# Attention context from recomputed, transposed scores instead of transposed probabilities

## The edit

The bytes are no longer stored. The softmax stage works on 19 tiles of 128 rows an image (12 of the first 128 queries of a head, 6 of two heads' next 64, one of all heads' last 4), and at its end turns each row's maximum and the logarithm of its sum into an additive term of its query, split in three bf16 parts and stored. The context stage computes the scores once more with keys on partitions and queries along the free dimension. Q is scaled and split in two bf16 parts, TensorE adds both products in PSUM, adds and subtracts 1.5 * 2^23 by matmuls of one row (which rounds), and adds the three parts of each query's term. One exponential on ScalarE then writes 16-bit integers, which VectorE casts to bf16 for the products with V. There are no transposes in the stage. The context has 192 rows in place of 3 x 128 with gaps, so the projection takes two matmuls per output in place of three. V is stored in the layout that the 128-row tiles need. In the embedding, the split of the turned layer norm reads PSUM in place of its copy. Semaphores are handed back at the end of each phase. The diff, cut to its core:

```diff
+                    nc.scalar.copy(lnT1[:, par, :], ps_l[:, 0, :]).then_inc(lnT_half, 1)
                     nc.scalar.activation(t2_top[:], ps_l[:, 1, :], ACT.Copy, scale=lower[:])
-                    nc.scalar.copy(lnT1[:, par, :], ps_l[:, 0, :])
...
+                    dve.wait_ge(lnT_half, g + 1)
+                    nc.vector.tensor_tensor(t1_lo[:, par, :], ps_l[:, 0, :], t1_hi[:, par, :].bitcast(F32), ALU.subtract)
                     dve.wait_ge(lnT_ready, g + 1)
-                    nc.vector.tensor_tensor(t1_lo[:, par, :], lnT1[:, par, :], t1_hi[:, par, :].bitcast(F32), ALU.subtract)
-                    nc.vector.tensor_tensor(t2[:, par, :], lnT2[:, par, :], t2_top[:].bitcast(F32),
+                    nc.vector.tensor_tensor(t2[:, par, :], ps_l[:, 1, :], t2_top[:].bitcast(F32),
...
+                    v = d["v"].rearrange("(n s) e -> n s e", s=S)[bass.ds(b, 1)].rearrange("a s e -> (a s) e")
+                    sp.dma_start(vf[:, par, 0:D], v[0:128]).then_inc(v_loaded[par], 16)
+                    for half in range(2):
+                        sp.dma_start(vf[64 * half:64 * half + 64, par, D:2 * D], v[128:192]).then_inc(v_loaded[par], 16)
+                    for i in range(2):
+                        for at, n, to, e in ((32 * i, 64, 2 * D, 64 * i), (32 * i + 16, 32, 2 * D + 64, 128 + 32 * i)):
+                            sp.dma_start(vf[at:at + 16, par, to:to + n],
+                                         v[192:S, e:e + n].rearrange("(o t) e -> o t e", o=1).broadcast_to(
+                                             [J, 4, n])).then_inc(v_loaded[par], 16)
...
+                    for k in range(3):
+                        u = 3 * b + k
+                        ps = ps_s[:, (par + k) % 2]
                         pe.wait_ge(n_ready, freed(u))
-                        score_matmuls(nc, pe, ps_s[:, (par + g) % 2], qki[:, par, :], g).then_inc(scores_ready, 1)
+                        if k == 0:
+                            for h in range(8):
+                                mm = head(ps, 2 * (h % J) + h // J, par, h, 0, 128, 0)
+                        elif k == 1:
+                            for h in range(8, 12):
+                                head(ps, 2 * (h - 8), par, h, 0, 128, 0)
+                            for h in range(8):
+                                mm = head(ps, 2 * (h // 2) + 1, par, h, 128, 64, 64 * (h % 2))
+                        else:
+                            for h in range(8, 12):
+                                head(ps, 2 * (h // 2 - J), par, h, 128, 64, 64 * (h % 2))
+                            pe.wait_ge(tails_ready, done(b))
+                            for i, g in enumerate((0, 1, 2, 0)):
+                                mm = nc.tensor.matmul(ps[32 * i:32 * i + 32, 2, 0:S], tails[:, par, g, :],
...
+                nc.scalar.activation(shift[:], rowsum[:], ACT.Ln).then_inc(logs_ready, 1)
+                for bank, to, cols, part in placed():
+                    act.wait_ge(shift_turned, bank + 1)
+                    nc.scalar.copy(left[(slice(0, B),) + to], turned(ps_s[:, bank // 4, bank % 4].rearrange("p (c r) -> p c r", r=128),
+                                                    cols, part)).then_inc(rows_high, 1)
...
+                nc.vector.scalar_tensor_tensor(out=shift[:], in0=shift[:], scalar=p.col("t2"), in1=max16[:],
+                                               op0=ALU.mult, op1=ALU.subtract).then_inc(shift_ready, 1)
+                dve.wait_ge(rows_high, 14)
+                for piece in range(3):
+                    nc.vector.tensor_copy(rows[:, :, 1, piece, 0, :], left[:, :, 2, :])
+                    nc.vector.tensor_copy(rows[:, :, 2, piece, 1, :], left[:, :, 0, :])
+                    nc.vector.tensor_copy(rows[:, :, 3, piece, 1, :], left[:, :, 1, :])
+                    step(nc.vector.tensor_copy(rows[:, :, 0, piece], left[:, :, 0:2, :]))
+                    if piece < 2:
+                        nc.vector.tensor_tensor(left[:, :, 0:2, :], left[:, :, 0:2, :], rows[:, :, 0, piece], ALU.subtract)
+                        step(nc.vector.tensor_tensor(left[:, :, 2, :], left[:, :, 2, :], rows[:, :, 1, piece, 0, :], ALU.subtract))
+                dve.sem_inc(rows_ready, 1)
...
+    MAGIC = 1.5 * 2.0 ** 23
...
-                    nc.scalar.activation(ex[:, g, :], n[:, par, g, :], ACT.Exp,
-                                         scale=p.col("neg_s_unit", 1, P)).then_inc(exp_ready, 1)
...
+                    nc.scalar.activation(at16[:, g % 2, 0:COLS_OF[g]].rearrange("p (i s) -> p i s", s=w),
+                                         ps_s[:, g % 2, 0:COLS_OF[g] // w, 0:w], ACT.Exp,
+                                         scale=p.col("s_unit")).then_inc(exp_ready, 1)
...
+                def add_scores(ps, h, par, first, n, at, tile, start):
+
+                    g, j = divmod(h, J)
+                    for q, mine in ((q_first, slice(32 * j, 32 * j + DH)), (q_rest, slice(32 * j, 32 * j + 32))):
+                        nc.tensor.matmul(ps[at:at + n, tile * S:(tile + 1) * S],
+                                         qk[mine, par, (G + g) * S + first:(G + g) * S + first + n],
+                                         q[mine, par, g * S:(g + 1) * S], start=(start and q is q_first), stop=False)
+
+                def round_scores(ps, j, n, at, width):
+
+                    for what in (plus, minus):
+                        nc.tensor.matmul(ps[at:at + n, 0:width], what[32 * j:32 * j + 1, 0:n],
+                                         ones[32 * j:32 * j + 1, 0:width], start=False, stop=False)
+
+                def bank_of_two(ps, j, par):
+
+                    add_scores(ps, j, par, 0, 128, 0, 0, True)
+                    add_scores(ps, j + 4, par, 0, 128, 0, 1, False)
+                    round_scores(ps, j, 128, 0, 2 * S)
+                    return nc.tensor.matmul(ps[:, 0:2 * S], ones[32 * j:32 * j + 3, 0:128], beta[32 * j:32 * j + 3, par, :],
+                                            start=False, stop=True)
+
+                def bank_of_third(ps, j, par):
+
+                    add_scores(ps, j + 8, par, 0, 128, 0, 0, True)
+                    add_scores(ps, j, par, 128, 64, 0, 1, False)
+                    add_scores(ps, j + 4, par, 128, 64, 64, 1, False)
+                    round_scores(ps, j, 128, 0, 2 * S)
+                    return nc.tensor.matmul(ps[:, 0:2 * S], choose[32 * j:32 * j + 12, :], beta[32 * j:32 * j + 12, par, :],
+                                            start=False, stop=True)
+
+                def bank_of_rests(ps, heads, par):
+
+                    for at, h in zip((0, 64), heads):
+                        add_scores(ps, h, par, 128, 64, at, 0, True)
+                        round_scores(ps, h % J, 64, at, S)
+                        mine = slice(32 * (h % J), 32 * (h % J) + 12)
+                        mm = nc.tensor.matmul(ps[at:at + 64, 0:S], choose[mine, 0:64], beta[mine, par, 0:S],
+                                              start=False, stop=True)
+                    return mm
+
+                def bank_of_tails(ps, par):
+                    for q, last in ((q_first, tails_first), (q_rest, tails)):
+                        for g in range(G):
+                            nc.tensor.matmul(ps[:, 0:S], last[:, par, g, :], q[:, par, g * S:(g + 1) * S],
+                                             start=(q is q_first and g == 0), stop=False)
+                    round_scores(ps, 0, 128, 0, S)
+                    for i in range(2):
+                        mm = nc.tensor.matmul(ps[:, 0:S], own[:, i, :], beta[:, par, i * S:(i + 1) * S],
+                                              start=False, stop=(i == 1))
+                    return mm
+
+                def scores(b, par, g):
+                    u, ps = 4 * b + g, ps_s[:, g % 2]
                     if g == 0:
-                        pe.wait_ge(vi_loaded[par], landed(b, par))
-                        pe.wait_ge(cx_copied, freed(b))
-                    if g == 2:
-                        pe.wait_ge(atT_by_act, b + 1)
+                        pe.wait_ge(parts_ready, done(b))
+                        pe.wait_ge(beta_loaded[par], 4 * landed(b, par))
+                    pe.wait_ge(exp_ready, u + 1)
+                    if g == 0:
+                        for j in range(3):
+                            mm = bank_of_two(ps[:, j], j, par)
+                    elif g == 1:
+                        bank_of_two(ps[:, 0], 3, par)
+                        for j in range(2):
+                            mm = bank_of_third(ps[:, 1 + j], j, par)
+                    elif g == 2:
+                        for j in range(2):
+                            mm = bank_of_third(ps[:, j], 2 + j, par)
                     else:
-                        pe.wait_ge(atT_by_dve, 2 * b + g + 1)
-                    for m in range(2):
-                        for j in range(J):
-                            h = J * g + j
```

(115 more changed lines are left out.)

485 lines of the change are left out of this document (273 added, 212 removed).

## The computation

```python
def fake_quant(x):          # symmetric, one scale for the whole tensor
    scale = jnp.maximum(jnp.max(jnp.abs(x)), 1e-08) / 127
    return jnp.clip(jnp.round(x / scale), -127, 127) * scale

qkv = jnp.einsum('bsd,ed->bse', x, fake_quant(w_in))
q, k, v = (fake_quant(to_heads(t)) for t in jnp.split(qkv, 3, axis=-1))
scores = fake_quant(jnp.einsum('bhqd,bhkd->bhqk', q, k) / jnp.sqrt(16.0))
attn = fake_quant(jax.nn.softmax(scores, -1))
ctx = fake_quant(jnp.einsum('bhqk,bhkd->bhqd', attn, v))   # heads joined to D
y = jnp.einsum('bsd,ed->bse', ctx, fake_quant(w_out))
```

## Where the time went without the edit

| what | us |
|---|---|
| median of 3 runs | 5341.8 |
| the profiled execution's own time | 5349.13 |
| its span | 5347.3 |
| busy: TensorE, VectorE, ScalarE, GpSimd | 2864.4, 4630.6, 3883.5, 1412.0 |
| softmax stage, first to last byte tile (L939) and exponential | about 1473 to 2953 |
| context stage, first product with V to last context store | 2994 to 3895 |
| projection stage, first scaling to last matmul | 3901 to 4144 |

### Its profile

The page is one execution under the profiler, slowest core; times in us unless marked ns, Lnnn a source line. Parts: engine busy times, 40 slices in busy tenths (PEclk is TensorE's granted clock), DMA queues, the critical chain, the costliest instruction groups (busy, mean ns, idle before and its releaser), DMA issues. The chain is left out here.

```text
span 5347.3 us, 103946 instructions
## 1 busy us (share of the span) xinstructions
PE 2864.4 (54%) x25499; PEld 2214.4 (41%) x25499; DVE 4630.6 (87%) x7957; ACT 3883.5 (73%) x9714; POOL 1412.0 (26%) x2822
## 2 busy tenths in 40 slices
PE   5777774444411111111111588888866005999998
PEld 5777773111100000000000466666644004888888
DVE  5777777999999999999999899999944997888884
ACT  4655554555499999999999699999966774566563
POOL 4555552111100000000000466666600002333330
PEclk9998886555555555555555555555555557999998
DMA  4666666888722222222222244444478773222221
GB/s 174 217 221 216 211 219 164 194 193 194 178 64 65 68 66 65 66 65 67 65 68 64 90 128 129 129 128 130 131 210 234 205 210 105 71 78 72 71 80 47
DMA packets 413047, 688.54 MB, mean 129 GB/s; under 512 B 41184, under 2 KB 264544, under 8 KB 406496
## 3 DMA queue, kind: packets, MB, share of 16 engines
q1 hardware_dynamic: 405936, 610.80, 39.8%
q10 hardware_dynamic: 7056, 77.07, 3.9%
HBM read 377.64 MB, written 310.08 MB: 129 GB/s over the span
## 5 line engine op out<-in xcount | busy, mean ns | idle before, releaser
L901 ACT ACTIVATE ex<-n_out,sc 98x196 f32<-98x196 uint8 x3072 | 1361.1, 444 | 103.2 <-DVE n_out L939 103.2
L626 PE MATMUL ps_s<-qki_in 16*98 16x196 bf16 x3072 | 218.0, 380 | 1263.4 <-DVE n_out L939 1254.1
L939 DVE SCALAR_TENSOR_TENSOR n_out<-ps_s,sc,max 98x1568 uint8<-98x1568 f32 x384 | 710.8, 1851 | 13.7
L1083 PE MATMUL ps_at<-identb,at 98*98 98x98 bf16 x6144 | 602.2, 285 | 184.9 <-DVE at L995 134.9
L927 DVE TENSOR_REDUCE rowmax<-ps_s 98x8 f32<-98x1568 f32 x384 | 683.5, 1780 | 3.2 <-PE ps_s L626 3.2
L1083 PEld LDWEIGHTS ps_at<-identb,at 98*98 98x98 bf16 x6144 | 540.4, 198 | 322.2 <-DVE at L995 272.8
L626 PEld LDWEIGHTS ps_s<-qki_in 16*98 16x98 bf16 x3072 | 94.8, 173 | 1386.6 <-DVE n_out L939 1369.6
L1037 ACT ACTIVATE c_ex<-n_in,sc 98x1568 f32<-98x1568 uint8 x384 | 601.1, 1603 | 33.5 <-DMA n_in<-scratch_n 30.8
L995 DVE TENSOR_SCALAR at<-c_ex,rowsum 98x196 bf16<-98x196 f32 x1920 | 609.2, 380 | 5.4 <-ACT c_ex L1037 5.4
L901 ACT ACTIVATION_READ_ACCUMULATOR ex<-n_out,sc (+1 forms) x3072 | 571.8, 186 | 0.0
L995 POOL TENSOR_SCALAR at<-c_ex,af_now 98x196 bf16<-98x196 f32 x1152 | 485.6, 432 | 0.0
(11 more groups left out here) (248 smaller groups left out, 8204.1 us busy)
## 6 DMA issues: line engine op xcount, KB each, us to landing
xp<-in_x ACTq DMA_DIRECT2D x49, 1536.0 KB, 6.3
scratch_n<-n_out SPq DMA_DIRECT2D x128, 450.2 KB
n_in<-scratch_n SPq DMA_DIRECT2D x128, 450.2 KB
scratch_qk<-qk SPq DMA_DIRECT2D x49, 768.0 KB, 3.7
qkf<-scratch_qk SPq DMA_DIRECT2D x512, 73.5 KB, 3.0
scratch_qki<-qki_out SPq DMA_DIRECT2D x128, 294.0 KB, 2.6
qki_in<-scratch_qki SPq DMA_DIRECT2D x128, 294.0 KB, 2.8
scratch_ctx<-cx SPq DMA_DIRECT2D x128, 294.0 KB, 2.9
```

Of the source, the lines that this page charges most:

```text
L626: mm = nc.tensor.matmul(ps[:, 2 * j + c, 0:S], qki[32 * j:32 * j + DH, g * S + c * P:g * S + (c + 1) * P], qki[32 * j:32 * j + DH, (G + g) ...
L901: ins = nc.scalar.activation(ex[:, (par + g) % 2, k * S:(k + 1) * S], n[:, par, g, k * S:(k + 1) * S], ACT.Exp, scale=p.col("neg_s_unit", ...
L939: nc.vector.scalar_tensor_tensor(out=n[:, par, g, :].rearrange("p (n s) -> p n s", s=S), in0=ps_s[:, slot, :, 0:S], scalar=p.col("neg_s_f" ...
L1083: mm = nc.tensor.transpose(ps_t[:, slot, j // 2, o:o + P], at[:, g, 2 * j + c, m * P:(m + 1) * P], p.identb[0:P, 0:P])
```

## Measured

The edit cost 26.5% of the run time.

The changed kernel took 6765.56 us (median of 3 runs, 6762.91 to 6766.09) against 5341.8: a ratio of 1.2654, 95% interval 1.2623 to 1.2685. The profiled execution's span is 6761.1 us, 1413.8 more than before.

A forecast was written before the change was run, and what follows sets the result against it. The prediction took TensorE in the context stage as the bound, at full clock, and summed 5,342 + 420 (context) - 200 (softmax) + 50 (scores) - 55 (projection) + 30 (constants and starts) to 5,590 us, likely between 5,420 and 6,900.

The forecast's parts named there:

- The direction and the bound: Whole kernel: slower, chance 0.90; TensorE bounds the context stage at either clock, with 23,128 columns per image.
- The clock: Context stage: TensorE's gapless stream gets the full 2.4 GHz rather than 1.2 GHz, held likelier at 6 to 4.
- The low-clock branch: Context stage at 1.2 GHz: 20.7 us per image, +1,750 us over 128 images; held less likely, 6 to 4 against.
- the whole low-clock sum: Whole kernel if the context stage runs at 1.2 GHz: about 6,900 us.
- The full-clock branch: Context stage at 2.4 GHz: 10.3 us per image, +420 us over 128 images; held likelier, 6 to 4.
- V's added small loads: Scores stage: more small loads of V cost +50 us.
- Embedding: Embedding stage: about nothing changes.
- Softmax: Softmax stage, bound by VectorE: -260 us from fewer tiles, 60 given back by its tail, -200 us net.
- the passes: Softmax stage: two full passes and one of three eighths replace three, -260 us.
- the new tail: End of softmax stage: logarithm, turning, splitting, a 4.8 MB store and a load before the next stage give back 60 us.
- constants and starts: Separate term of the sum for constants and starts: +30 us.
- Projection: Projection stage, 80% on DMA: loading half the context saves 55 us.

## Afterwards

### Why the prediction was wrong

**The direction and the bound were right.** The prediction said that the context stage decides, that TensorE would bound it with 23,128 columns of scores, rounding and shifts an image, and that the kernel would be slower at either clock. It was 1424 us slower (1.2654). Of that, the context stage is +1153 us: 16.0 us an image in place of 7.02, with TensorE busy all of it. This is the main cause. Without the rounding matmuls (and so without rounding) the kernel took 6114 us, 652 less; TensorE's share of the work sets the stage. (The column count is right, though the prediction spoke of twelve banks: there are eleven.)

**The clock was the step that failed.** The prediction took it for likelier, 6 to 4, that a stream without gaps is granted 2.4 GHz, and so put its figure at 5,590 us. The stage stayed at a granted clock of 0.50 for all of its 2053 us, though TensorE was busy in 2,052 of 2,054. With the same matmuls, in the same order, on all 128 rows of the array instead of 1 to 32 (its output then means nothing), the clock was 1.00 and the kernel took 6209 us, 557 less. With only the rounding and shift matmuls on all rows, their added rows holding zero weights, and the same output, it was 1.00 in most of the stage and 0.98 over all of it. So the low clock went with how few rows the stream addressed, which the prediction had named and weighed too lightly. In both runs the banks also lay side by side less; issuing the banks in turn had more matmuls side by side and stayed at 0.50, but no run separates the rows of one matmul from how many run at once. The Trainium skill, page "TensorE: Matmul & The Clock Gate", section "Part 1: The HAM clock gate", has the clock follow how busy the engine has been; by that rule this stage would have run at the full clock, and the measurement, 0.50 with TensorE busy all the time, decides against it for this stream of few rows.

**The low-clock branch was too dear.** The prediction gave 20.7 us an image for 1.2 GHz, and got 16.0. It held that neighbours overlap only at a change of partitions, by about a tenth. In the trace four banks of two heads, 7,840 columns, or 6.5 us one after the other, took 3.2 us: matmuls of the next bank, on other rows, start while this one's are under way, as here, where the scores of the second bank (from 4002.57) run beside the rounding of the first:

```profile
4002.56 0.36 PE L1214 MATMUL ps_at<-c_q_rest,c_qk 32*128 32x196 bf16 x1
4002.57 0.34 PE L1214 MATMUL ps_at<-c_q_first,c_qk 16*128 16x196 bf16 x1
4002.71 0.36 PE L1214 MATMUL ps_at<-c_q_rest,c_qk 32*128 32x196 bf16 x1
4002.72 0.53 PE L1221 MATMUL ps_at<-c_ones,c_plus 1*128 1x392 bf16 x1
4002.87 0.37 PE L1214 MATMUL ps_at<-c_q_first,c_qk 16*128 16x196 bf16 x1
```

On the other hand thirty products with V took 2.8 us and not 2.0, since they change their shape ten times, at 0.12 us or so each. With the banks issued in turn the kernel took 6410 us, 13.2 us an image, at the same clock. That the whole low-clock sum, about 6,900 us, lies near the measured 6766 is luck: the context stage was priced 600 us too dear and the scores stage 467 too cheap. The full-clock branch erred the other way: it gave 10.3 us an image, and the kernel with all rows took 11.6; there the 23,128 columns took 9.7 us, about the 9.6 that they are one after the other, and the products with V 1.9.

**The scores stage was mis-sized tenfold: +517 us against +50.** The prediction gave V's added small loads 50 us without a working, and left out who asks for them. Seven requests for V in place of one go through SyncE, which works on them one after the other: 8.7 us an image in place of 4.7, with no wait, where the DMA engines were 43% busy. With four of the seven moved to ScalarE, and not a byte less, the kernel took 6436 us, 330 less.

**Embedding: -95 us against nothing.** With that edit alone undone the kernel took 6869 us, 104 more, and the stage's clock was 0.90 again in place of 0.98. The edit lets the split start after the first copy and read PSUM, and TensorE's next transposes wait for the split. TensorE's wait before the products for Q and K fell from 150.8 to 43.4 us over the same 126 matmuls; part of that came back as a new wait of 65.9 us, 62.9 of it for GpSimd, before the embedding's own.

**Softmax: close, by luck.** It came to -164 us, where the prediction had -260 for the passes, +60 for the new tail and +30 for constants and starts. Two full passes and one of three eighths took 10.0 us an image (VectorE 93% busy) where they had taken 11.6: -197 us. Tail, store and starts together added 33 and not 90. The two errors, 63 and 57 us, cancel.

**Projection: +3 us against -55.** Half the context bytes and two matmuls in place of three gave nothing. The stage's DMA share fell from 0.80 to 0.60 while its length stayed, so bandwidth was not its limit. The loads are two requests an image where they were one. In the trace SyncE's three requests an image (0.34, 0.48 and 0.44 us, 0.2 us apart) follow each other all the time, as in the scores stage, and start again after 1.84 us; the stage takes 1.90 us an image. So SyncE's requests may be the limit here too; no run tried it.

The stages' measured differences add up to the whole: 5,347 - 95 + 517 - 164 + 1153 + 3 = 6,761 us, the span of the profile.

With the clock and the requests repaired the kernel would still be slower: all rows filled gives -557 and four requests moved -330, together an estimate of about 5,880 us if they add up, which was not run. The context stage took 7.02 us an image before, set by VectorE, and with TensorE at the full clock and all rows filled it takes 11.6.

### What to carry to other kernels

Moving elementwise work to TensorE turns it into columns, and a matmul of few rows costs as many as one of 128 (196 columns took 0.16 us at 1.2 GHz on 16 rows, and 0.15 to 0.16 on 128), unless others lie beside it: count the columns per image before anything else, and take the clock from a stage whose matmuls use as many rows as yours will. A busy engine at half the clock can be a sign that rows are few. Zero weights on the spare rows brought the clock up, but each change of shape that they add, and each pair of matmuls that can no longer lie side by side, takes some of it back: about 150 us were left of 557. Count DMA requests per queue as well as bytes: a stage in which no engine and no DMA engine is busy may be one queue's issuing.

### What the runs showed of the hardware

TensorE's granted clock depended on the rows that its matmuls addressed: 0.50 with TensorE busy all the time and 1 to 32 rows for most columns, 1.00 with 128, and 0.98 over the stage with 59% of its score, rounding and shift columns on 128 rows, the added rows holding zero weights. Before the change, a stage mostly of transposes of 98 rows at 85% busy had stayed at 0.50, and the projection with 64 and 128 rows, 71% busy, is at 0.50 too, so rows are not the whole rule; what else counts was not tried.

A change of a matmul's row or column shape cost about 0.14 us at 1.2 GHz and 0.09 us at 2.4 GHz, on top of the columns, with nothing beside it. Matmuls of the same shape on different row groups ran side by side: four at once in the time of one, 0.16 us a set of 196 columns at 1.2 GHz.

One small request that repeats its source over four groups of partitions (2 to 4 KB) held SyncE for 0.8 us, against 0.35 us for one of 96 KB; thirteen requests one after the other set the length of the scores stage while the DMA engines were 43% busy.
